# Small-head attention in groups of four heads: queries split token by token and stacked by one bfloat16 transpose a head

## The edit

The queries now come with tokens on the partitions. ScalarE, VectorE and GpSimd cut them tile by tile of 128 tokens and write the six stacked parts of each head side by side (GpSimd the two tiles of the second sequence); one bfloat16 transpose for each head and tile stacks them, and one ScalarE copy takes four heads. The plain scores are ordered by groups of four heads and 256 queries, one head at a time. Each of the eight groups turns its maxima and sends them into the stack by itself. The units begin after 16 maxima, and 48 follow, two in each of the first 24 units. Half of the output is turned and placed while the last units run. In layer 1 the transposes of the norm fall away. In layer 3 the query projection gives tokens on the partitions, its bias becomes a row spread by a matmul while layer 1 ends, and the two maxima over partitions (queries, output) go through a TensorE transpose, a VectorE reduction and a matmul with ones in place of a GpSimd all-reduce. In the feed-forward stages GpSimd makes its first two cuts of weights ahead of the router's step, and after the norm; the layer 2 self-attention waits for its norm there too.

```diff
             else:
                 norm.gpsimd(pool)
-                router.gpsimd(pool)
+                pool.wait_ge(norm.normed.sem, norm.normed.at(TT))
                 for j in range(2):
                     cut(j, j)
+                router.gpsimd(pool)
...
+        q_parts, rest = sb("q_parts", [P, TT, H, 6, HD], BF16), c.z[:]
...
+        STEPS = 8 * GROUPS
+        AHEAD = 16
+        units = [(b, g, kt) for b in range(B) for g in range(G) for kt in range(KTILES)]
+        PLAIN_UNITS = (STEPS - AHEAD) // 2
+
+        def plain_step(p):
+
+            return p // 32, p % 2, 4 * (p // 8 % G) + p % 8 // 2, 6 + p % 2
...
+            pool.wait_ge(q_split.sem, q_split.at(2))
+            G_, own_, both = nc.gpsimd, c.pool_own, slice(2, 4)
+            q_ready(pool, TT)
+            settle(pool, own_, G_.tensor_copy(copies(both, 0, 3), spread(q, both, 3)))
+            settle(pool, own_, G_.tensor_tensor(by_head(rest, both), by_head(q, both), first_copy(both, 0), ALU.subtract))
+            settle(pool, own_, G_.tensor_copy(copies(both, 3, 5), spread(rest, both, 2)))
+            G_.tensor_tensor(first_copy(both, 5), by_head(rest, both), first_copy(both, 3), ALU.subtract)\
+                .then_inc(q_split.sem, 2)
...
+            for i in range(GROUPS):
+                b, g = i // G, i % G
+                sp.wait_ge(m_kept.sem, m_kept.at(i + 1))
                 for part in range(3):
-                    sp.dma_start(q_stack[STACK + part:STACK + part + 1, :, b * S:(b + 1) * S],
-                                 m_turned[part * H:(part + 1) * H, b * S:(b + 1) * S]).then_inc(m_stacked[b].sem, 16)
+                    sp.dma_start(q_stack[STACK + part:STACK + part + 1, 4 * g:4 * g + 4, b * S:(b + 1) * S],
+                                 m_turned[4 * part:4 * part + 4, i % 2, :]).then_inc(m_stacked[i % 2].sem, 16)
...
-            if norm is not None:
-                norm.tensor(pe)
...
+            def stack(b):
+
+                for t in (2 * b, 2 * b + 1):
+                    pe.wait_ge(q_split.sem, q_split.at(t + 1))
+                    for g in range(G):
+                        if b and t == 2:
+                            pe.wait_ge(q_kept.sem, q_kept.at(g + 1))
+                        bank = ps[0:STACK, g, :].bitcast(BF16)
+                        for r in range(4):
+                            at = r * S + (t % 2) * P
+                            last = nc.tensor.transpose(bank[:, at:at + P],
+                                                       q_parts[:, t, 4 * g + r].rearrange("p a e -> p (a e)"), c.ident_bf[:])
+                        if t % 2:
+                            last.then_inc(stacked_q.sem, 1)
+
+            def plain_scores(p):
+                b, half, h, bank = plain_step(p)
+                if p < AHEAD:
+                    pe.wait_ge(q_kept.sem, q_kept.at(p // 8 + 1))
+                if p >= 2:
...
+                i = n // KTILES
                 if n < 2:
-                    pe.wait_ge(maxed.sem, maxed.at(PAIRS))
+                    pe.wait_ge(q_kept.sem, q_kept.at(GROUPS))
                 else:
                     pe.wait_ge(exped.sem, exped.at(n - 1))
-                if n % 16 == 0:
-                    pe.wait_ge(m_stacked[b].sem, m_stacked[b].at(48))
+                if kt == 0:
+                    pe.wait_ge(m_stacked[i % 2].sem, m_stacked[i % 2].at(48 * (i // 2 + 1)))
...
+            def turn_out(t):
+                pe.wait_ge(kept.sem, kept.at(G * (t // 2 + 1)))
+                for g in range(G):
+                    last = nc.tensor.transpose(ps[:, out_bank(t), g * P:(g + 1) * P], outT[:, g, t * P:(t + 1) * P],
+                                               c.ident[:])
+                last.then_inc(turned.sem, 1)
+
+            stack(0)
+            for p in range(AHEAD):
+                plain_scores(p)
+                if p == 7:
+                    stack(1)
+                if p == 10:
+                    turn_maxima(0)
             turned_scores(0)
             for n in range(len(units)):
-                plain = between.get(n, ())
                 if n + 1 < len(units):
                     turned_scores(n + 1)
-                for p in plain[0:1]:
-                    plain_scores(p)
+                if n < PLAIN_UNITS:
+                    plain_scores(AHEAD + 2 * n)
                 mix(n)
-                for p in plain[1:]:
-                    plain_scores(p)
-                if n == LAST:
-                    turn_maxima(1)
-                if beside is not None and n == 3 * LAST - 4:
+                if n < PLAIN_UNITS:
+                    plain_scores(AHEAD + 2 * n + 1)
+                if n % KTILES == 0 and n // KTILES + 1 < GROUPS:
+                    turn_maxima(n // KTILES + 1)
+                if beside is not None and n == PLAIN_UNITS + 2:
+                    pe.wait_ge(maxed.sem, maxed.at(STEPS))
                     beside.sum_means(pe)
-            for t in range(TT):
-                pe.wait_ge(kept.sem, kept.at(len(units) // KTILES))
-                for g in range(G):
-                    last = nc.tensor.transpose(ps[:, t, g * P:(g + 1) * P], outT[:, g, t * P:(t + 1) * P], c.ident[:])
-                last.then_inc(turned.sem, 1)
+                if n in (PLAIN_UNITS + 4, PLAIN_UNITS + 5):
+                    pe.wait_ge(maxed.sem, maxed.at(STEPS))
+                    if beside is not None:
+                        pe.wait_ge(beside.mean_ready.sem, beside.mean_ready.at(4))
+                    turn_out(n - PLAIN_UNITS - 4)
+            for t in (2, 3):
+                turn_out(t)
...
+            def keep_maxima(i):
+                act.wait_ge(m_transposed.sem, m_transposed.at(i + 1))
+                nc.scalar.copy(m_turned[:, i % 2, :], m_bf(i)).then_inc(m_kept.sem, 1)
+            for t in range(2):
+                q_ready(act, t + 1)
+                nc.scalar.copy(copies(slice(t, t + 1), 0, 3), spread(q, slice(t, t + 1), 3)).then_inc(q_topped.sem, 1)
+            for t in range(2):
+                act.wait_ge(q_rest.sem, q_rest.at(t + 1))
+                nc.scalar.copy(copies(slice(t, t + 1), 3, 5), spread(rest, slice(t, t + 1), 2)).then_inc(q_mid.sem, 1)
+            for i in range(GROUPS):
+                b, g = i // G, i % G
+                act.wait_ge(stacked_q.sem, stacked_q.at(i + 1))
+                nc.scalar.copy(q_stack[0:STACK, 4 * g:4 * g + 4, b * S:(b + 1) * S],
+                               ps[0:STACK, g, :].bitcast(BF16).rearrange("p (r n) -> p r n", r=4)).then_inc(q_kept.sem, 1)
             keep_maxima(0)
+
             for n, (b, g, kt) in enumerate(units):
                 _, nq = span(kt)
-                if n == LAST + 3:
-                    keep_maxima(1)
+                if n % KTILES == 2 and n // KTILES + 1 < GROUPS:
+                    keep_maxima(n // KTILES + 1)
...
+            for t in range(2):
+                ts = slice(t, t + 1)
+                dve.wait_ge(q_topped.sem, q_topped.at(t + 1))
+                V.tensor_tensor(by_head(rest, ts), by_head(q, ts), first_copy(ts, 0), ALU.subtract).then_inc(q_rest.sem, 1)
+            for t in range(2):
+                ts = slice(t, t + 1)
+                dve.wait_ge(q_mid.sem, q_mid.at(t + 1))
+                V.tensor_tensor(first_copy(ts, 5), by_head(rest, ts), first_copy(ts, 3), ALU.subtract).then_inc(q_split.sem, 1)
...
+            for p in range(AHEAD):
+                maxima(p)
+                if p % 8 == 7:
+                    split_maxima(p // 8)
             for n, (b, g, kt) in enumerate(units):
-                for p in between.get(n, ()):
-                    maxima(p)
-                if n == LAST - 1:
-                    split_maxima(1)
-                if beside is not None and n == 2 * LAST - 3:
+                if n < PLAIN_UNITS:
+                    maxima(AHEAD + 2 * n)
+                    maxima(AHEAD + 2 * n + 1)
+                    if kt == KTILES - 1:
+                        split_maxima(n // KTILES + 2)
+                if beside is not None and n == PLAIN_UNITS:
                     beside.sums_of_weights(dve)
-                if beside is not None and n == 3 * LAST - 2:
+                if beside is not None and n == PLAIN_UNITS + 2:
                     beside.means(dve)
+                if n in (PLAIN_UNITS + 4, PLAIN_UNITS + 5):
+                    place(n - PLAIN_UNITS - 4)
...
-        small_head_attention(nc, c, "l1x", c.hT, c.values, H, True, finish, norm, beside, after)
+        small_head_attention(nc, c, "l1x", c.h, None, c.values, H, True, finish, norm, beside, after)
...
+            pool.wait_ge(norms[1].normed.sem, norms[1].normed.at(TT))
...
+        T_.matmul(ps[:, 2, 0:D], self.ones[0:1, :], c.q_row[:], start=True, stop=True)
...
+        self.nc.scalar.copy(c.q_bias[:], c.ps[:, 2, 0:D]).then_inc(self.kept.sem, 1)
...
-            nc.gpsimd.partition_all_reduce(all_largest[:], largest[:], P, bass.bass_isa.ReduceOp.max)\
-                .then_inc(all_reduced.sem, 1)
...
```

(191 more changed lines are left out.)

79 lines of the change are left out of this document (22 added, 57 removed).

## What the kernel has to compute

```python
x = x + tanh(g_xattn[1]) * L1_xattn(layernorm(x), ctx, ctx)       # causal softmax attention, no projections
x = x + tanh(g_ffn[1]) * L1_ffn(layernorm(x), ...)                # routed experts
...
x = x + tanh(g_xattn[3]) * L3_xattn(layernorm(x), ctx, ctx, ...)

def L3_xattn(query, key, value, ...):
    q = bitlinear(query, q_w, q_b)      # sign weights; y = x @ bw.T + b; then scaled by 127/max|y| and clipped
    k, v = bitlinear(key, k_w, k_b), bitlinear(value, v_w, v_b)   # 4 heads of keys for 16 of queries
    sim = einsum('bghnd,bhsd->bghns', qg, kh)
    attn = softmax(sim / sqrt(16))
    x = layernorm(attn @ v) * ln_g + ln_b
    return bitlinear(x, o_w, o_b)
```

## The kernel as it stood

| | us |
|---|---|
| median of 3 runs | 929.46 (927.97 to 929.95) |
| profiled execution, its own time | 930.0 |
| its span | 928.2 |
| PE busy in the span | 783.2 |
| DVE busy | 542.2 |
| ACT busy | 292.9 |
| POOL busy | 241.3 |

### Its profile

The page is one execution under the profiler, slowest core; times in us unless marked ns, Lnnn a source line. Parts: engine busy times, 40 slices in busy tenths (PEclk is TensorE's granted clock), DMA queues, the critical chain, the costliest instruction groups (busy, mean ns, idle before and its releaser), DMA issues.

```text
span 928.2 us, 13128 instructions
## 1 busy us (share of the span) xinstructions
PE 783.2 (84%) x4554; PEld 583.9 (63%) x4583; DVE 542.2 (58%) x1158; ACT 292.9 (32%) x499; POOL 241.3 (26%) x142
## 2 busy tenths in 40 slices
PE   6898795899889999369999994899996779737997
PEld 3666685444578866258888883788884323325886
DVE  5677875873465561545656656555555875256555
ACT  1233230436533202133434322233320336513331
POOL 3504350100144225032223301245530000013451
PEclk9999998979989999779999998799997779956999
DMA  9601355000222002331111002132220000002210
GB/s 321 166 4 48 65 83 72 1 2 3 91 84 85 23 1 52 106 132 46 46 46 45 11 1 70 43 93 85 85 79 6 0 2 2 1 23 68 85 51 23
DMA packets 23115, 52.24 MB, mean 56 GB/s; under 512 B 3235, under 2 KB 7715, under 8 KB 23075
## 3 DMA queue, kind: packets, MB, share of 16 engines
q1 hardware_dynamic: 23075, 51.71, 20.2%
HBM read 49.01 MB, written 2.49 MB: 55 GB/s over the span
## 4 chain that ended last, share of the span: by engine, by line
PE 72%; DVE 19%; issue 3%; ACT 3%; POOL 2%; DMA 0%; DVEq 0%; ACTq 0%; POOLq 0%
PE ps L893 20%; PE ps L902 10%; PE ps L1279 3%; PE ps L1261 3%; PE ps L1818 3%; PE ps L1232 3%; PE ps L1781 3%; DVE l3x_top L1355 2%; PE ps L1807 2%; PE ps L1734 2%; PE ps L1216 2%; PE ps L1736 2%; PE ps L1735 2%; PE ps L352 2%; PE ps L1519 2%
## 5 line engine op out<-in xcount | busy, mean ns | idle before, releaser
L978 POOL TENSOR_TENSOR l2f_w_rest<-slots,l2f_w_top 128x768 fp32r<-128x768 f32 x25 | 52.5, 2104 | 65.7 <-ACT l2f_w_top L934 51.2
L1855 POOL TENSOR_TENSOR l2a_w_rest<-l2a_w,l2a_w_top 128x1536 fp32r<-128x1536 f32 (+1 forms) x16 | 38.0, 2375 | 116.5 <-ACT l2a_w_top L1882 115.8
L352 PE MATMUL ps<-ident,h 128*128 128x128 f32 x80 | 17.6, 386 | 58.2 <-DVE h L314 36.7
L352 PEld LDWEIGHTS ps<-ident,h 128*128 128x128 f32 x80 | 13.6, 203 | 61.2 <-DVE h L314 29.3
L893 PE MATMUL ps<-h_top,l2f_w_top 128*128 128x512 f32 x100 | 44.9, 449 | 0.0
L978 POOL TENSOR_TENSOR l0f_w_rest<-slots,l0f_w_top 128x768 fp32r<-128x768 f32 x16 | 32.1, 2016 | 47.7 <-ACT l0f_w_top L934 47.7
L1355 DVE TENSOR_REDUCE l3x_top<-ps 128x1 f32<-128x512 f32 (+1 forms) x48 | 39.1, 864 | 9.0 <-PE ps L1232 8.8
L978 POOL TENSOR_TENSOR l3f_w_rest<-slots,l3f_w_top 128x768 fp32r<-128x768 f32 x16 | 32.9, 2063 | 35.8 <-ACT l3f_w_top L934 32.1
L1023 DVE TENSOR_TENSOR l2f_acted<-l2f_acted,ps 128x512 f32<-128x512 f32 x25 | 17.2, 688 | 42.5 <-PE ps L893 42.5
L1355 DVE TENSOR_REDUCE l1x_top<-ps 128x1 f32<-128x384 f32 (+3 forms) x48 | 35.7, 776 | 10.7 <-PE ps L1236 10.4
L1967 DVE COPY l_kT<-ps 128x384 f32<-128x384 f32 x32 | 16.4, 553 | 42.3 <-PE ps L1793 42.3
(11 more groups left out here) (478 smaller groups left out, 2355.6 us busy)
## 6 DMA issues: line engine op xcount, KB each, us to landing
slots<-in_moe_w SPq DMA_DIRECT2D x55, 384.0 KB, 3.1
l2a_w<-in_l2a_w SPq DMA_DIRECT2D x8, 768.0 KB, 4.4
k_stack<-in_fp_w SPq DMA_DIRECT2D x8, 384.0 KB, 12.0
k_stack<-l0x_k_bounce SPq DMA_DIRECT2D x12, 256.0 KB
l2a_w<-in_l2a_w SPq DMA_DIRECT2D x8, 256.0 KB, 3.1
z<-in_fp_s SPq DMA_DIRECT2D x4, 384.0 KB
k_stack<-in_fp_s SPq DMA_DIRECT2D x4, 384.0 KB
l0x_k_bounce<-l0x_k_parts SPq DMA_DIRECT2D x3, 512.0 KB, 4.1
```

The costliest lines, as they stand in the source:

```text
L352: last = self.nc.tensor.transpose(self.c.ps[:, k, t * P:(t + 1) * P], piece, self.c.ident[:])
L978: nc.gpsimd.tensor_tensor(w_rest[:, slot, :], slots[:, slot, :], w_top[:, slot, :], ALU.subtract)\
L1855: nc.gpsimd.tensor_tensor(w_rest[:, slot, lo:hi], w[:, slot, lo:hi], w_top[:, slot, lo:hi], ALU.subtract).then_inc(cut.sem, 2)
```

## Timing with the edit

Change in run time: -1.1%.

| | before | after |
|---|---|---|
| median | 928.73 us (4 runs, 927.97 to 929.95) | 919.10 us (4 runs, 916.84 to 920.43) |
| ratio, 95% interval | | 0.9893 [0.9868, 0.9917] |
| profiled execution, its own time | 930.0 | 916.84 |
| its span | 928.2 | 914.9 |
| PE, DVE, ACT, POOL busy | 783.2, 542.2, 292.9, 241.3 | 773.0, 546.6, 298.9, 250.4 |

A forecast was written before the change was run, and what follows sets the result against it. The prediction took VectorE and TensorE in turn as the bound where the change acts. Gains in layers 1 and 3 and from earlier cuts, less costs of 1.4 and 1 us, summed to 13.8 us: 916 us, between 905 and 926.

The forecast's parts named there:

- an earlier cut of expert weights: Feed-forward stages: cutting expert weights earlier was to save about 1 us.
- starting the units: Layer 1 attention: the same structure as layer 3 was to save 5.5 us again.
- the transposes and copy that fall away: Layer 1: losing the transposes of the norm and their copy was to save 1.98 and 0.70 us.
- half of the output has already been turned: Layers 1 and 3: turning half of the output early was to save about 1.5 us in both.
- The first unit: Layer 3: after sixteen maxima at 0.75 us and a 2 us pause, units start near 744 instead of 757.
- The end: Layer 3: the units end near 799.5 against 805.2 at the end of the last mix, 5.5 us saved.
- The first 24 units: Layer 3: 48 maxima take 33.6 us, six groups some 2 us each for splitting and copying, 46 us.
- the last eight units: Layer 3: after the spread maxima, eight units at 1.19 us each take 9.5 us.
- the strongest way to the other side: Eight small transfers of maxima a layer each delay units 1.5 us or more: 24 us, 940 us; slower had chance 0.08.
- The maxima over partitions: Layer 3: two maxima replacing a 0.39 us GpSimd step by TensorE and VectorE steps were to cost 1.4 us.
- The bias row: Layer 3 query projection: the bias row was to cost 1 us.

## Review

### Why the prediction came out right in time, and where its steps were wrong

The forecast was 916 us from a sum of 13.8 us of gains; measured were 919.10 us, 9.6 less than before. The direction was right and the time lies in the range, but the sum was put together from the wrong terms. That it came this close is luck: a gain of 4 to 6 us that it did not have stood in for about half of what it expected elsewhere and did not get. The whole change except the two waits that brought this gain took 924.90 us, 4.0 less than the kernel before.

**The main cause that was missed: GpSimd's cuts blocked VectorE.** GpSimd cuts weights (it subtracts one part of them from the whole). The forecast gave 1 us to an earlier cut of expert weights and had no term for the wait in front of the cut. The wait did the work. The earlier place itself, ahead of the router's step, acts in layer 3 only, and the stretch through its experts took 87.3 us against 86.8. In layer 2 of the kernel before the four steps that scale the normalised rows (VectorE, from and to SBUF, 128x256 each) start within 0.1 us of a GpSimd subtraction of weights, also from and to SBUF. With both running, one step took 3.5 us, until the cut of 3.42 us ended, and the four together 4.29 us; with the cut held back until the norm is done, the four took 1.14 us, and the cut, which nothing waited for that early, simply came later. This happened at two places, in the self-attention and in the feed-forward stage, 3.1 us each. The layer 2 stretch of the trace became 7.3 us shorter, and 7.2 with the two waits alone; where the 1 us beyond these 6.2 comes from is not shown. The two waits alone, added to the kernel before, took it from 928.92 to 924.82 us; taken out of the changed kernel they gave back 5.8 us (924.90), but there a third collision appears, in layer 3, where the cuts have moved ahead of the router's step (four steps 4.34 us). So they are worth 4 to 6 us, about half of the measured gain, for two lines that the forecast passed over.

The Trainium skill says this in "SBUF — State Buffer", section "Who interferes with whom": VectorE's second pair of SBUF ports is GpSimd's only pair, it is held for a whole instruction, and the one that issues second blocks fully; it counts `tensor_scalar` among the operations that may take the pair. This trace agrees: the cut had started 0.07 us before the scaling step, which took 3501 ns, and its neighbours took 342 ns. The profile before had the evidence in one row, a VectorE operation ten times as long as others of its form.

**Layer 1: the size was nearly right, most of it was lost behind it.** The forecast was 5.5 us from starting the units (a sequence, four heads and 128 keys each) early and 2.7 us from the transposes and copy that fall away, 8.2 by their end. On the stage's own time the last copy of the units' output starts 6.0 us earlier (235.0 against 240.8 in a stage that starts 0.2 later). Another 2.3 us are gained between it and the next norm, where half of the output has already been turned; the forecast had 1.5 for that in both layers together. That makes the 8.3 us of the trace. But the norm then waits for TensorE, which still has the projection of layer 3's keys and values in front of it: the norm's transposes start at 244.34 where they started at 250.71, a gain of 6.4. From there to the end of the experts another 3.3 us go. Of these 0.65 are lost from the transposes to the router (4.34 us against 3.69): ScalarE has the copies of the values and of the bias row in front of its share of the turned rows, at 244.53 and 245.02. The rest goes with the clock, which no run tests by itself. The two waits of GpSimd have no part in it: from the norm's root to the end of the experts it takes 73.4 us in the kernel before with and without them, and 78.4 in the changed kernel with and without them. In the first gate and up products the granted clock was 0.70 (252.50 to 260.50) where it had been 0.83 (258.00 to 265.30), and in the next 15 us 0.89 where it had been 1.00; the levels are 1.2 and 2.4 GHz, and both follow a stretch at 0.50 for the router's scores. As a share of full speed this is 4.1 us missing against 1.2, 2.8 more (an estimate from these four stretches and clocks). At the end of layer 1's experts 3.1 us were left. The forecast took the gain of a stage as the gain of the kernel and did not ask what ended the next wait.

**Layer 3: the start was right, the end was not.** The first unit was forecast near 744 us on the old time axis; it started at 734.62 in a stage that began 10.3 us earlier, so at 744.9. The end was forecast at 799.5 and came at 803.7 on that axis (799.5 against the old 805.2 is a gain of 5.7, not the 5.5 in the sum). The first 24 units took 44.6 us, near the 46 of the forecast. The step that failed is the last eight units, priced at 1.19 us each (9.5 us) from a stretch in which nothing but units ran. They took 14.2 us (779.20 to 793.36). In the first four of them no engine is full (TensorE busy 5.28, VectorE 2.93 of 7.40 us): behind them the last group waits for its maxima, which were reduced only just before and have to be cut, turned, copied and sent. In the last four, 6.8 us, the turning of half of the output stands between the units (0.58 and 0.59 us), and the last exponential is waited for 1.03 us. The forecast had named the round trip of the maxima as the strongest way to the other side, at 24 us. It was real but small, since most of it runs under other work: with one transfer in place of three a full group of four units took 7.04 us instead of 7.40, layer 3's units ended 2.1 us earlier, and the kernel took 913.45 us against 919.10, a difference of which the trace shows only 2.1. In all, 12.1 us of earlier start became 1.5 us at the end of the units and 2.8 at the next norm, because 24 maxima and their scores were only moved from in front of the units into them, and TensorE was busy 6.72 and VectorE 6.32 of each 7.40 us there.

**The maxima over partitions cost nothing in the end.** The forecast charged 1.4 us for two of them, which go through TensorE and VectorE in place of a GpSimd all-reduce. Each became about 0.75 us longer: from VectorE's reduction to the scale 0.55 us before and 1.30 after for the queries, 0.69 and 1.4 for the output. But before the change the next GpSimd step after the second all-reduce started 1.64 us late, with no wait that the profile shows (1.23 us in the kernel before with the two waits), and in the three kernels without the two all-reduces of layer 3 that gap is gone. The bias row, charged 1 us, was measured by no run alone; its copy on ScalarE took 0.38 us.

What stays open: the two waits (4.1 us) and all the rest (4.0 us, with the third collision in it), each measured by itself, add up to 8.1 of the 9.6 us; the runs of one of these kernels spread by several us (918.57 to 926.73 with the waits alone), so a finer split is not to be had from them.

### What to carry to other kernels

Look in the trace for an operation on VectorE that takes several times its usual time, and see what GpSimd was doing then: a GpSimd pass that nobody waits for should start after the short VectorE steps on the path, not beside them. When work is moved from in front of a pipelined loop into it, price the loop again with the moved work in it, and its tail by the round trip that still has to finish, not by the old rate. A gain inside a stage counts only as far as the next step does not wait for something else: look what it waits for once the stage ends earlier.

### What the runs showed of the hardware

Beside a GpSimd subtraction of 128x1536 elements (3.42 us) a VectorE scaling of 128x256 took 3501 ns instead of 342; beside two of 128x768 two of the four scaling steps were long, the longest 1892 ns. A transfer of 2 KB from SBUF to SBUF took 0.57 us to issue on the queue of SyncE and landed 1.61 us after the start of its issue, and three issues went one after the other; one transfer of 6 KB landed after 1.89 us. In the two kernels with the two partition all-reduces of layer 3, the GpSimd step behind the second one came 1.64 and 1.23 us after its input was ready; the trace has an instruction MODIFY_POOL_CONFIG at 824.3 and 817.8, right after that all-reduce, and the step starts 7.5 and 7.1 us behind it. In the three kernels without them it came within 0.1 us of its input. The time of a run varied more after the two waits were added (918.57 to 926.73) than before (926.77 to 930.05); the two shortest runs had the highest mean granted clocks of TensorE, 0.934 and 0.930 against 0.921 to 0.925 in the other eight. Why the clock differs was not looked into.
